# Mask penalties and score shifts by 32x32 bf16 tiles on TensorE, with three smaller changes

## The diff under test

The penalties no longer come through the full array. `pen_turn` and `pen_move` lay the penalty and its transpose out in four copies by 32 rows, and each bank's penalty is then written by four 32x32 tiles, sixteen matmuls for four banks, column strip by column strip. In `scores` sixteen more bring the shifts from two rows of each 32-row strip. `bias_pen`, the three DMAs that copied it (`copy_room`) and the VectorE spread (`pen_room`) are gone. The bias of the values is added in ScalarE's copy of the output, and its matmuls in `values` are gone. In the last feed-forward the first sum of the rounding is written into the gate's PSUM bank, which is held until the rounding ends. The lists of all engines are ordered anew.

```diff
             def values(g):
...
                 for b in range(GB):
-                    pe.matmul(out[:, b * P:(b + 1) * P], ones[:], high(parts[:, 0:P]), start=True, stop=False)
-                    last = pe.matmul(out[:, b * P:(b + 1) * P], ctx[:, g * GB + b, :], w["wvT"],
-                                     start=False, stop=True)
+                    last = pe.matmul(out[:, b * P:(b + 1) * P], ctx[:, g * GB + b, :], w["wvT"], start=True, stop=True)
...
             def peaks(g, b):
...
-                for out in outs:
-                    pe.matmul(out[:, 0:HPG * LC].rearrange("p (h k) -> p h k", h=HPG), identb,
-                              pen[:].unsqueeze(1).broadcast_to([P, HPG, LC]), start=True, stop=False)
+                for c in range(U):
+                    for i, out in enumerate(outs):
+                        at, to = slice(i * RG, (i + 1) * RG), slice(c * RG, (c + 1) * RG)
+                        pe.matmul(out[to, 0:HPG * LC].rearrange("p (h k) -> p h k", h=HPG), identb[at, at],
+                                  pen_rows[at, c, :].unsqueeze(1).broadcast_to([RG, HPG, LC]), start=True,
+                                  stop=False, tile_position=(i * RG, c * RG))
...
             def scores(g, b):
...
+                for c in range(U):
+                    for i, out in enumerate(outs):
+                        at, to = slice(i * RG, (i + 1) * RG), slice(c * RG, (c + 1) * RG)
+                        pe.matmul(out[to, :].rearrange("p (h q) -> p h q", h=HPG), identb[at, at],
+                                  penT_rows[at, c, :].unsqueeze(1).broadcast_to([RG, HPG, P]), start=True,
+                                  stop=False, tile_position=(i * RG, c * RG))
                 pe.wait_ge(n_placed[j], 32)
-                for i, out in enumerate(outs):
-                    pe.matmul(out[:], select, bias_pen[:, j % ROOMS, HPG * i:HPG * (i + 1), :].rearrange("p h q -> p (h q)"),
-                              start=True, stop=False)
+                for c in range(U):
+                    for i, out in enumerate(outs):
+                        pair, to = slice(i * RG, i * RG + 2), slice(c * RG, (c + 1) * RG)
+                        pe.matmul(out[to, :], lift[pair, to], shift_rows[pair, j % ROOMS, :], start=False, stop=False,
+                                  tile_position=(i * RG, c * RG))
...
-            def copy_room(r):
-                sp.wait_ge(pen_spread, 1)
-                sp.dma_start(bias_pen[:, r], bias_pen[:, ROOMS - 1]).then_inc(room_copied[r], 16)
...
-                    sp.dma_start(bias_pen[LC + t:LC + t + 1, j % ROOMS], nT[row:row + NH, g]).then_inc(n_placed[j], 16)
+                    sp.dma_start(shift_rows[t:P:RG, j % ROOMS, :], nT[row:row + NH, g]).then_inc(n_placed[j], 16)
...
-                outs = [banks.take(pe, ("gu", i), j, (hidden_ready, j + 1)) for i in range(2)]
+                outs = [banks.take(pe, ("gu", i), j, (qh.rounded if i == 0 else hidden_ready, j + 1)) for i in range(2)]
...
             def h_adding(g, b):
                 j = GB * g + b
-                qh.adding(own, j, h_a(j), h_m(j))
+                qh.adding(own, j, h_a(j), h_m(j), banks.of[("gu", 0), j][:, 0:IN])
...
-                act.copy(duo[:, g, 0, b * P:(b + 1) * P], bank("on", j, P)).then_inc(oT_ready, 1)
+                act.activation(duo[:, g, 0, b * P:(b + 1) * P], bank("on", j, P), ACT.Identity,
+                               bias=w["bv"][:, 0:1]).then_inc(oT_ready, 1)
```

More of the change, by code:

```diff
@@ L65 @@
         taps_sum@0 taps_spectrum@1 spectra.0@2 spectra.1@3 turn0.0@4 turn0.1@5 inverse.0@6 gates.0@7 gates.1@0
[L66 to L74, removed]
@@ L85 @@
[L85 to L89, removed]
-    "vector": """
[L91 to L126, removed]
@@ new lines @@
+        inverse.1@1 mixes.0@2 keys.0@4 mixes.1@5 finals.0@3 rank_product@7 keys.1@6 turn0.2@1 finals.1@2
+        any_rows@3 spectra.2@0 pen_move@5 pen_turn@4 turn1.0@2 spectra.3@3 queries.0@7 gates.2@0 peaks.00@2415
+        inverse.2@7 peaks.01@6032 turn0.3@7 mixes.2@4 turn1.1@1 inverse.3@5 gates.3@7 queries.1@6 finals.2@4
+        mixes.3@1 peaks.10@0537 peaks.11@6412 turn_shifts.0@0 values.0@5 turn1.2@0 values.1@3 values.2@7
+        values.3@0 finals.3@6 queries.2@5 scores.00@3417 peaks.20@0625 turn_shifts.1@3 weigh.00@4 turn1.3@1
@@ new lines @@
+        peaks.21@7062 scores.01@3514 turn_raw.00@7 kv_rows.0@0 queries.3@6 scores.10@3251 peaks.30@7460
+        turn_shifts.2@3 weigh.01@2 peaks.31@5137 weigh.10@4 scores.11@2605 turn_raw.01@1 turn_raw.10@4
+        turn_on.00@3 kv_rows.1@7 scores.20@2631 scores.21@0547 turn_on.01@2 turn_shifts.3@6 weigh.11@3
+        weigh.20@1 project.0@2 turn_on.10@6 turn_raw.11@0 turn_raw.20@5 scores.30@3126 scores.31@4705
+        turn_on.11@3 weigh.21@1 weigh.30@2 project.1@6 turn_raw.21@3 kv_sums.0@4 turn_raw.30@1 turn2.0@7
@@ new lines @@
+        turn_on.20@2 turn_on.21@6 weigh.31@0 turn_on.30@3 project.2@5 turn_raw.31@2 ffn_hidden.0@1674
+        turn_on.31@0 turn2.1@5 turn_weight.0@2 project.3@1 ffn_hidden.1@6305 lows.0@7 lows.1@4 ffn_out.0@1
+        turn2.2@6 ffn_out.1@3 turn2.3@0 ffn_hidden.2@5741 ffn_hidden.3@6035 lows.2@7 turn3.0@4 turn3.1@1
+        kv_sums.1@6 ffn_out.2@0 features.0@7 features.1@4 lows.3@1 energies.0@3 ffn_out.3@0 feature_rows.0@5
+        energies.1@7 turn_e.0@4 feature_rows.1@6 kv_rows.2@1 turn3.2@0 turn_e.1@3 self_out.0@4 features.2@7
@@ new lines @@
+        turn3.3@5 self_out.1@6 feature_rows.2@0 features.3@4 energies.2@3 energies.3@7 turn4.0@5
+        feature_rows.3@6 turn_e.2@1 lin_queries.0@0 turn_e.3@4 self_out.2@3 turn_weight.1@5 turn_weight.2@7
+        kv_rows.3@1 numerators.0@0 turn4.1@3 kv_sums.2@4 self_out.3@2 turn_weight.3@5 lin_queries.1@6
+        lin_out.0@3 kv_sums.3@4 turn_weight.4@0 turn_weight.5@1 turn4.2@2 lin_queries.2@6 turn_weight.6@2
+        turn_weight.7@7 turn_weight.8@3 numerators.1@6 numerators.2@6 lin_out.1@4 turn4.3@5 lin_out.2@0
@@ new lines @@
+        lin_queries.3@1 numerators.3@2 lin_out.3@5 turn5.0@6 gate_up.00@41 gate_up.01@70 turn5.1@3 gate_up.10@26
+        gate_up.11@51 turn5.2@3 gate_up.20@04 gate_up.21@61 turn_hidden.00@3 turn_hidden.01@7 turn5.3@4
+        gate_up.30@31 gate_up.31@42 down.0@1 turn_hidden.10@5 turn_hidden.11@0 down.1@7 turn_hidden.20@6
+        turn_hidden.21@2 down.2@5 turn_hidden.30@0 turn_hidden.31@6 down.3@3""",
+    "vector": """
+        value_clears.4 value_clears.5 value_clears.6 phases.0 phases.1 exponents phases.2 phases.3 phases.4
+        phases.5 phases.6 phases.7 stats0.0 state_weights moments0.0 oscillations guard0.0 shift0.0 stats0.1
+        moments0.1 guard0.1 shift0.1 products.0 y_cos.0 products.1 y_cos.1 stats0.2 stats0.3 moments0.2
+        moments0.3 guard0.2 guard0.3 split_biases.0 gating.0 masks.0 shift0.2 masks.1 shift0.3 split_biases.1
+        add0.0 masks.2 masks.3 stats1.0 gating.1 masks.4 moments1.0 guard1.0 w_peaks.0 add0.1 shift1.0 w_peaks.1
+        any_copy stats1.1 w_scales.0 w_inverses.0 products.2 penT_copy pen_copy query_bias.0 moments1.1
+        w_scales.1 guard1.1 y_cos.2 products.3 peak.000 value_clears.7 shift1.1 peak.001 y_cos.3 peak.002
+        peak.003 peak.010 peak.011 gating.2 peak.012 query_bias.1 add0.2 stats1.2 peak.013 moments1.2 gating.3
+        guard1.2 shifts.0 w_inverses.1 shift_rests.0 peak.100 shift1.2 peak.101 peak.102 peak.103 peak.110
+        peak.111 peak.112 w_adding.0 add0.3 peak.113 stats1.3 query_bias.2 moments1.3 guard1.3 shifts.1
+        w_taking.0 shift1.3 shift_rests.1 peak.200 peak.201 peak.202 peak.203 peak.210 peak.211 w_peaks.2
+        w_scales.2 peak.212 peak.213 invert_sums.00 w_inverses.2 normalize.00 shifts.2 query_bias.3 w_adding.1
+        query_own.20 query_own.21 w_taking.1 shift_rests.2 peak.300 peak.301 peak.302 peak.303 peak.310 peak.311
+        query_own.22 query_own.23 peak.312 peak.313 invert_sums.01 query_own.30 query_own.31 key_features.0
+        normalize.01 query_own.32 invert_sums.10 shifts.3 shift_rests.3 normalize.10 w_adding.2 query_own.33
+        add1.0 invert_sums.11 invert_sums.20 stats2.0 w_taking.2 normalize.11 normalize.20 moments2.0 guard2.0
+        apply2.0 add1.1 invert_sums.21 normalize.21 stats2.1 invert_sums.30 moments2.1 normalize.30 add1.2
+        guard2.1 invert_sums.31 stats2.2 normalize.31 apply2.1 moments2.2 guard2.2 add1.3 stats2.3 moments2.3
+        apply2.2 guard2.3 apply2.3 add2.0 stats3.0 add2.1 moments3.0 stats3.1 moments3.1 guard3.0 guard3.1
+        shift3.0 shift3.1 key_features.1 add2.2 stats3.2 moments3.2 guard3.2 energy_max.0 shift3.2 add2.3
+        stats3.3 energy_max.1 moments3.3 guard3.3 invert.0 invert.1 shift3.3 self_add.0 stats4.0 moments4.0
+        guard4.0 self_add.1 stats4.1 shift4.0 energy_max.2 energy_max.3 moments4.1 key_features.2 guard4.1
+        invert.2 invert.3 shift4.1 query_features.0 self_add.2 stats4.2 moments4.2 reciprocals.0 guard4.2
+        ratios.0 self_add.3 key_features.3 shift4.2 query_features.1 stats4b.0 stats4.3 moments4b.0 moments4.3
```

(123 more changed lines are left out.)

109 lines of the change are left out of this document (31 added, 78 removed).

## What the kernel has to compute

```python
# layer 0, cross-attention: 16 heads of 8 features, 128 queries, 120 keys
V = split_heads(v @ w_v.T + b_v)
scores = jnp.einsum('bhqd,bhkd->bhqk', Q, K) / np.sqrt(HD)
scores = jnp.where(mask == 0, -1e9, scores)
weights = jax.nn.softmax(scores, axis=-1)
out = jnp.einsum('bhqk,bhkd->bhqd', weights, V)
# layer 1, last feed-forward: every fp4_linear rounds its input in blocks of 16
h = jax.nn.silu(fp4_linear(x, w_gate)) * fp4_linear(x, w_up)
x = x + fp4_linear(h, w_down)
```

## Baseline

| | |
|---|---|
| time, median of 3 | 166.56 us (166.56 to 166.58) |
| the profiled execution's own time | 166.54 us |
| span in the profile, slowest core | 164.7 us |
| TensorE matmuls busy | 137.8 us (84%) |
| VectorE busy | 123.6 us (75%) |
| ScalarE busy | 112.1 us (68%) |
| GpSimd busy | 60.6 us (37%) |

### Profiler output for the unedited kernel

How to read it: one execution, slowest core, us unless ns; L and a number is a source line. 1 busy time by engine, 2 the same in 40 slices (tenths; PEclk the granted TensorE clock), 3 DMA queues, 4 the chain that set the end, 5 groups by cost and what they waited for, 6 DMA issues and landing times.

```text
span 164.7 us, 3205 instructions; the slowest of 8 cores (164.3 to 164.7 us)
## 1 busy us (share of the span) xinstructions
PE 137.8 (84%) x1011; PEld 91.7 (56%) x1016; DVE 123.6 (75%) x428; ACT 112.1 (68%) x295; POOL 60.6 (37%) x98
## 2 busy tenths in 40 slices
PE   0299998999999999899999998999783388757873
PEld 0178664647444344564787767888562245335752
DVE  5749898999996929025556735479999999999681
ACT  3637896777858366586788799999963484655341
POOL 5118416360318000004314511113056456957900
PEclk9999999999999999999999999999999758999999
DMA  5799100170000000000000000000000000000003
GB/s 64 245 247 322 48 0 0 73 317 2 6 0 4 0 6 4 6 2 0 4 0 0 6 0 0 4 0 2 0 0 0 0 0 0 6 0 0 2 0 127
DMA packets 3360, 6.17 MB, mean 37 GB/s; under 512 B 976, under 2 KB 2160, under 8 KB 3344
## 3 DMA queue, kind: packets, MB, share of 16 engines
q1 hardware_dynamic: 3344, 5.97, 12.3%
HBM read 3.81 MB, written 0.52 MB: 26 GB/s over the span
## 4 chain that ended last, share of the span: by engine, by line
PE 63%; ACT 14%; DVE 11%; issue 5%; POOL 4%; DMA 2%; ACTq 0%; DVEq 0%
PE bank L631 5%; PE bank L691 4%; PE bank L607 4%; PE bank L646 4%; PE bank L627 4%; PE bank L498 4%; PE bank L603 4%; PE bank L528 3%; PE bank L481 3%; PE bank L829 3%; POOL bias_pen L317 3%; PE bank L809 2%; PE bank L490 2%; ACT xn L277 2%; PE bank L754 2%
## 5 line engine op out<-in xcount | busy, mean ns | idle before, releaser
L267 POOL TENSOR_TENSOR n_rs<-n_ve,neg_half 128x2 f32<-128x2 f32 x28 | 20.1, 719 | 73.0 <-DVE n_ve L262 67.8
L999 DVE TENSOR_REDUCE nm<-bank 128x4 f32<-128x480 f32 x32 | 19.1, 643 | 3.8 <-PE bank L607 3.8
L1278 ACT ACTIVATE probs<-bank 120x512 f32<-120x512 f32 x32 | 17.3, 607 | 6.6 <-PE bank L631 5.7
L277 ACT ACTIVATE xn<-x,n_nb,n_rs 128x128 f32<-128x128 f32 x40 | 17.6, 496 | 5.5 <-DVE n_nb L271 5.3
L1203 ACT COPY xT<-bank 128x256 f32<-128x256 f32 x24 | 9.0, 379 | 8.2 <-PE bank L481 7.9
L809 PE MATMUL bank<-guT,xT 128*128 128x352 f32 x32 | 12.4, 538 | 2.2 <-ACT xT L1203 2.2
L251 DVE BATCH_NORM_STATS2 n_st<-x 128x6 f32<-128x128 f32 x48 | 11.4, 279 | 0.2
L809 PEld LDWEIGHTS bank<-guT,xT 128*128 128x128 f32 x32 | 6.8, 225 | 6.6 <-issue 3.9
L1015 DVE RECIPROCAL rd<-bank 128x16 f32<-128x16 f32 x8 | 2.0, 254 | 11.2 <-PE bank L656 11.2
L1436 POOL TENSOR_TENSOR x<-x,all_rows 128x256 f32<-128x256 f32 x12 | 9.2, 778 | 0.9 <-DVE xn L284 0.9
L631 PE MATMUL bank<-q_own,kT 32*128 32x512 f32 x64 | 9.1, 640 | 0.0
(11 more groups left out here) (213 smaller groups left out, 378.6 us busy)
## 6 DMA issues: line engine op xcount, KB each, us to landing
bias_pen<-bias_pen SPq DMA_DIRECT2D x3, 512.0 KB, 4.1
all_late<-in_all_late SPq DMA_DIRECT2D x1, 755.0 KB, 11.3
all_rows<-in_all_rows SPq DMA_DIRECT2D x1, 576.0 KB, 8.6
all_early<-in_all_early SPq DMA_DIRECT2D x1, 515.5 KB, 7.0
x<-in_x SPq DMA_DIRECT2D x4, 128.0 KB, 6.0
ctx<-in_ctxT SPq DMA_DIRECT2D x1, 512.0 KB, 9.5
out<-x SPq DMA_DIRECT2D x4, 128.0 KB, 1.9
all_first<-in_all_first SPq DMA_DIRECT2D x1, 257.5 KB, 4.5
```

The costliest lines, as they stand in the source:

```text
L267: pool.tensor_tensor(self.rs[:, g, :], self.ve[:, g, :], self.half[:], ALU.pow).then_inc(self.rstd_ready, 1)
L277: last = act.activation(out[:, b, :], x[:, b, :], ACT.Identity, bias=self.nb[:, g, b:b + 1], scale=self.rs[:, g, b:b + 1])
L999: dve.tensor_reduce(nm[:, g, b, HPG * i:HPG * (i + 1)], banks.of["peak", u][:, 0:HPG * LC].rearrange("p (h k) -> p h k", h=HPG), AX.X, ALU ...
L1278: act.activation(probs[:, j % 2, 4 * i:4 * i + 4, :].rearrange("p h q -> p (h q)"), banks.of["score", u][0:LC, :], ACT.Exp, scale=float(HD ...
```

## A guess before measuring

TensorE was taken to bound the chain from about 30 to 83 us. Savings of 3.7 (peaks), 0.5 (values' bias) and 0.5 us (orders and rest) sum to 4.7, taken as 3.8: 162.8 us, range 159.3 to 166.2.

## Measured

The kernel now needs 3.1% less time.

The kernel after took 161.98 us (median of 10), the kernel before 166.70 us on the same chip: ratio 0.9693, with a 95% interval of 0.9665 to 0.9721. That is 4.7 us less. All ratios are those of executions in which no die (half of the chip's cores) ran slow at a lowered clock.

The account below looks back on a forecast made before the run.

Parts of the forecast that it names:

- What a small tile costs: Attention on TensorE: each 32x32 tile costs about 32 ns, read from the weighing, if tiles run side by side.
- The peaks' penalties: Penalty matmuls of `peaks` on TensorE: from 0.97 to 0.5 us per sequence with sixteen tiles, 3.7 us less in all.
- the scores need 32 tiles: no gain: Penalties and shifts of `scores` on TensorE: 32 tiles take about 1.0 us per sequence, no gain and none lost.
- The other side: Rival, attention on TensorE: tiles in one row strip queue, `scores` cost 7.8 us more, near 173 us; chance of slower 0.13.
- How much turns into waits: Attention: some of the 4.7 us sum turns into waits for exponentials and maxima, so 3.8 us is taken.
- The rounding sum in PSUM: Last feed-forward: same count of VectorE instructions, a bank held longer; zero, give or take half a microsecond.
- The new orders, with the rest 0.5 us: Attention: spread and penalty copies fall away, scores' penalties skip waiting for placed shifts; with new orders, 0.5 us less.

## Looking back

### Why the prediction was right, and where its steps missed

The forecast was 162.8 us (159.3 to 166.2) and faster at 0.83; 161.98 us was measured. The main cause is the one it named: the 32x32 tiles take TensorE time out of an attention that TensorE paced. With the tiles alone put into the kernel before, in its old order, it took 163.09 us against 166.73 (ratio 0.9791); with everything but the tiles, 169.0 us (ratio 1.0101). Most of the steps were off in size, and that the sum came within 0.8 us is in part luck. On core 2, in us:

| kernel | first product of the peaks at | from there to the last projection | from there to the end | end |
|---|---|---|---|---|
| before | 26.9 | 59.7 | 78.0 | 164.7 |
| before, with the tiles alone | 26.8 | 56.2 | 78.0 | 161.0 |
| after, without the tiles | 26.8 | 61.4 | 76.6 | 164.8 |
| after | 26.3 | 54.8 | 76.8 | 157.9 |
| after, with the rounding sum in SBUF | 26.8 | 54.8 | 77.9 | 159.6 |

- **What a small tile costs.** The prediction took 32 ns each, from the weighing with its 32 instructions in 1.01 us. Measured: sixteen in 0.35 to 0.43 us, and sixteen more right behind them in 0.22 us, 14 ns each. So the weighing's rate was no issue rate; it has eight instructions in each of four column strips, which may have to run one behind the other (not tested). The peaks' penalties saved about 0.55 us per sequence instead of 0.46, and "the scores need 32 tiles: no gain" was wrong: 0.97 us became 0.58, 3.1 us over eight sequences. The Trainium skill, TensorE: Matmul & The Clock Gate, section Measured speedup vs the span model, says that the time of a pack of tiles is that of one matmul plus about 4 ns for each further tile, and gives 660 ns for a pack of sixteen. The trace agrees with the rule: one 32x512 tile lasts 384 ns (median) here, which would make 384 + 15 x 4 = 444 ns (an estimate by that rule), and sixteen lasted 0.43 us from first start to last end, so that the 660 ns do not hold for these packs. What a pack adds to a stream of them is less still, as the next pack starts 0.22 to 0.23 us behind it.
- **The other side.** If tiles of one row strip queued behind each other, sixteen would take the old 0.97 us and the kernel about 173 us; they took 0.35 to 0.43 us.
- **How much turns into waits.** The prediction took 0.9 us off a sum of 4.7. TensorE shed about 8.0 us, but from the first product of the peaks to the last projection the kernel gained 4.9 us (59.7 to 54.8). In the chain of that stretch VectorE went from nothing to 9 us, 3.2 of them six row maxima in a row. With the penalties left out altogether, 4.6 us less for TensorE, the stretch was only 1.0 us shorter still. TensorE was busy for 53.0 of its 54.8 us and VectorE and ScalarE for 42 each, and yet TensorE no longer set the pace alone. Busy time did not tell who was on the chain.
- **The rounding sum in PSUM, "zero, give or take half a microsecond".** Putting it back to SBUF in the kernel after gave a ratio of 0.9802 against 0.9693, about 1.8 us; on a core it cost 1.1 to 1.4 us behind the attention (77.9 to 78.2 us against 76.8). The prediction counted VectorE instructions, of which there are as many, and did not ask what they collide with. With two SBUF inputs the second step took 668 ns, with one in PSUM 512 ns, and GpSimd's product went from 956 to 861 ns. The Trainium skill, SBUF — State Buffer, section SBUF: two separate sides, says that a VectorE operation with two SBUF inputs and a GpSimd operation that reads SBUF exclude each other for the whole instruction; the durations agree with that. The other half of the term, that a bank is held longer, is real too: in the old order, with the sum in PSUM alone and other banks, the kernel took 172.01 us, with TensorE waiting 1.73 and 2.05 us for a bank.
- **The new orders, with the rest 0.5 us.** Without the tiles they are no gain: the attention takes 61.4 us with them, 59.7 in the old order. With the tiles they are one: 54.8 us (with the values' bias gone as well), 56.2 in the old order. So the tiles are worth 3.5 us of the attention in the old order and 6.6 in the new one. Orders, bias and other banks were not separated further, so how the 1.4 us between 56.2 and 54.8 divide stays open, and so does the start 0.6 us earlier.

A part was not foreseen, and it took back some of what the steps above gave beyond the forecast: core 2 ends 6.8 us earlier, the slowest core 4.4 us. After the change, the cores differ by 2.5 us where they differed by 0.4, and the last one has a granted clock of 0.955 against 0.978, lost from about 108 us on, where TensorE of both these cores is busy for only 12 to 13 of 20 us. It does not come with the tiles: without them, in the new order, the cores differ by 2.8 us; with them, in the old order, seven of the eight lie within 0.7 us, and the eighth had started its peaks about 2 us late. What in the new order brings the lower clock was not tested.
